# One projection for keys and queries, row copies by transfer, squares of the first norm on ScalarE, and a new order of the unit

## The chip, the cores and the metric

One core of a Trainium2 chip runs one program. The time is the device time in microseconds (us) of one execution, from its start to its end; the span of a profile goes from the first to the last instruction. The engines are TensorE (PE; its weight loads are shown apart as PEld), VectorE (DVE), ScalarE (ACT), GpSimd (POOL) and SyncE (SP), which mostly issues transfers. Each runs its own list of instructions in order, and they meet by semaphores. SBUF is the memory of 128 partitions that all engines read; PSUM, in eight banks, is where TensorE writes.

## What is computed

32 sequences of 256 tokens, 128 features wide, pass through a gated linear attention of 16 heads, a residual sum and a norm, then a mixture of 8 experts with 2 of them for each token, a residual sum and a norm:

```
q = x @ Wq;  k = x @ Wk * 4**-0.5;  v = x @ Wv;  gate = silu(x @ Wg + bg)
state = state * exp(log_sigmoid(x @ Wg1 @ Wg2) / 16) + k v^T        # scan over the 256 tokens
o = layernorm over each head of (q state)
x = layernorm(x + (gate * o) @ Wo)                                   # the first norm
top 2 of x @ gate_w.T, softmax of the two;  y = sum of w * (silu(x @ w1[e]) @ w2[e])
out = layernorm(x + y)
```

A head has 4 key and 8 value features, so keys and queries have 64 features, and every key feature meets 8 value features.

## The kernel before, in words

*Stage A* handles 8192 tokens in 16 units of 512 columns (`UNIT`). Features lie on partitions, tokens on columns, so the recurrence is VectorE's scan along the columns. The 16 x 4 x 8 states of a token are four groups (`G`) of 128 rows: in each, rows 0 to 63 and rows 64 to 127 hold the 64 key features for two of the 8 value features. That is why `ks` and `qs` hold keys and queries twice, in the lower and the upper 64 partitions: the weights `[Wk, Wk]` and `[Wq, Wq]` produce them twice, in a projection each (lines 648 to 662; each is 128x128 against 128x512).

For a unit, TensorE projects keys, decays, queries, gate inputs and four groups of values (line 646). ScalarE copies keys and queries out of PSUM (lines 471, 497), forms the softplus of the decays with three activations (456, 463, 465) and, after VectorE's log-sigmoid (873), its exponential (480); it also forms the gate between two table loads (487 to 491). VectorE multiplies keys with each group of values (882), scans (890) and multiplies with the queries (900). TensorE sums the heads with a centring matrix (686); ScalarE squares (503), VectorE sums over each head (906), ScalarE takes the root by logarithm and exponential (507, 509), VectorE scales (914). TensorE turns the result (642), VectorE applies the gate (924), and TensorE adds the output projection (710) to the residual (702) in two PSUM banks, two blocks of 128 tokens in each, beside the 8 expert logits of each token.

The first norm: VectorE takes statistics of four blocks (`layer_stats`, 932), aggregates them (`layer_aggr`, 940), ScalarE takes the root (`layer_root`), VectorE the shift (`layer_shift`, 947), and ScalarE applies scale and shift with 4 activations (`layer_apply`, 529). The logits' two largest are found by `top_logits` (959) and `top_experts` (968). From them come one-hot masks (975, 990), counts before each token by small matrix products (`positions`), slot numbers (1007, 1017), and GpSimd's 8 indirect transfers a unit, which scatter the rows to the experts' places in DRAM (415).

The order of the work is written out by hand, one list per engine, in functions named `body(s, k)`. Iteration `s` holds work of four units at once: the projections of unit `s+1`, the scans of unit `s`, heads and norm of `s-1`, routing of `s-2`. SP loads x for a unit, four units ahead, and at the start the constants, x of units 1 to 3, the first expert weights `w1` (2 MB) and the second `w2` (8 loads).

The first weights are split in two parts that TensorE takes in its faster format: ScalarE rounds (`split_lead`, 536; four instructions, in iterations 1 and 2), GpSimd subtracts (421; four of 128x1024).

*Stage B* runs 71 tiles of 256 rows of one expert each: SP loads rows, TensorE turns them (642), VectorE splits them (1084, 1086) and copies the tile's weights (1074, 1075), TensorE forms the hidden layer (791) and the output (806), ScalarE applies silu (586) and each row's weight (598), GpSimd scatters the result (434). VectorE also forms each row's weight and destination (`fields`, 1194 to 1203); for a tile four later they wait until the earlier one's rows have been given back. The first 45 tiles need the tokens of units 0 to 12 alone, and VectorE's table of tiles is made right behind stage A. *Stage C* adds the two experts' rows and takes the second norm.

Of the kernel before, what the change touches and what calls it, by code (L numbers as in the profile page):

```python
# [28 lines left out]
P = 128  # L29
# [94 lines left out]
SETUP = {"ident": P, "gate_w": E, "Wg1": 16, "Wv": D, "bg": 1}  # L124
OTHERS = {"center": G * P, "tri": 2 * P, "numbers": 4 * E, "WoT": D, "Wo": D, "Wo_gate": E}


def build(nc, x, projections, setup, others, Wg2, w1, w2, out):
    with ExitStack() as ctx:  # L129
# [26 lines left out]
        def columns(name, widths):  # L156
# [7 lines left out]
        setup_c, (idn, gw, wg1, wv_c, bgc) = columns("setup_c", SETUP)  # L164
        others_c, (cen, tri_f, iota_e, wot, wo, wogw) = columns("others_c", OTHERS)
        idn_gw = setup_c[:, 0:DE]
        wo_wogw = others_c[:, sum(OTHERS.values()) - DE:]
# [9 lines left out]
        WK, WQ, WG, WD, WV = range(5)  # L177
# [24 lines left out]
        st6 = sb("st6", [P, TL, 6])  # L202
        mv = sb("mv", [P, TL, 2])
        lln = sb("lln", [P, TL])
        lrs = sb("lrs", [P, TL])
        lsh = sb("lsh", [P, TL])
# [64 lines left out]
        k_ps, d_ps, q_ps, z_ps, v_ps = (sem(s) for s in ("k_ps", "d_ps", "q_ps", "z_ps", "v_ps"))  # L271
        k_sb, q_sb = sem("k_sb"), sem("q_sb")
        abs_sb, sexp_sb, sln_sb, lsd_sb, dec_sb, gate_sb = (
# [5 lines left out]
        lchain, lln_sb, lrs_sb, lsh_sb, y_sb = (  # L279
            sem(s) for s in ("lchain", "lln_sb", "lrs_sb", "lsh_sb", "y_sb"))  # L280
# [39 lines left out]
        def _(sp):  # L320
# [17 lines left out]
            steps(sp, XB, XB, UNITS, UNITS - 1, XB, load_x)  # L338
# [55 lines left out]
        def _(pool):  # L394
# [24 lines left out]
            for e in range(0, E, 2):  # L419
                pool.wait_ge(w1hi_sb, e // 2 + 1)  # L420
                nc.gpsimd.tensor_tensor(w1lo[:, e:e + 2, :], w1s[:, e:e + 2, :], w1hi[:, e:e + 2, :].bitcast(F32),  # L421
                                        ALU.subtract).then_inc(w1lo_sb, 1)
# [24 lines left out]
        def _(act):  # L447
# [10 lines left out]
            def softplus(s, k):  # L458
# [4 lines left out]
                nc.scalar.activation(soft[:], soft[:], ACT.Exp, scale=-1.0).then_inc(sexp_sb, 1)  # L463
                act.wait_ge(sexp_sb, s.n + 1)
# [28 lines left out]
            def copy_q(s, k):  # L493
                if has(k, 0, UNITS):
                    act.wait_ge(q_ps, s.n + 1)
                    wait(act, qst_sb, (s.n - 1) * G)
                    nc.scalar.activation(qs[:, s.par], qbank, ACT.Copy).then_inc(q_sb, 1)
# [18 lines left out]

            def layer_root(s, k):
                if has(k, 0, UNITS):
                    act.wait_ge(lchain, (s.n + 1) * 8)
                    wait(act, y_sb, s.n * TL)  # L520
                    root(mv[:, :, 1], lln[:], lrs[:], eps[:, 0:1], lln_sb, lrs_sb, s.n)

            def layer_apply(s, k):
# [3 lines left out]
                act.wait_ge(lsh_sb, s.n + 1)  # L527
                for t in range(TL):
                    nc.scalar.activation(yres[:, bass.ds(s.n * TL + t, 1), 0:D].rearrange("p a d -> p (a d)"),
                                         wbank[t], ACT.Identity, bias=lsh[:, t:t + 1], scale=lrs[:, t:t + 1]  # L530
# [16 lines left out]
            for stage in (copy_k, softplus_in, copy_q, softplus):  # L547
                stage(Step(0, 0, XB), 0)

            def body(s, k):  # L550
                k1, k2, kn = (None,) * 3 if k is None else (k - 1, k - 2, k + 1)
                row_fields(s - 2, k2)
# [757 lines left out]
```

## Time and profile before

| | us |
|---|---|
| three runs | 566.92, 568.74, 569.31 |
| median | 568.74 |
| the profiled execution | 568.34 |
| its span | 566.3 |

| engine | busy us | share of the span |
|---|---|---|
| PE | 503.4 | 89% |
| DVE | 430.1 | 76% |
| ACT | 329.2 | 58% |
| POOL | 315.9 | 56% |

Shares are means over three stages; stage A goes to about 252 us, stage B to about 512 us. The page cuts the span in 40 slices of 14.2 us; a digit is the busy share in tenths:

```profile
PE   4798899999999999966899999999999999993892
DVE  1789999999999999997676666666666666660695
ACT  1466666667777666643455555555555555553287
```

A timeline row has its start, its length, engine, line, operation, what it writes and reads, and how many instructions were merged; in brackets the engine's idle time before it and who ended it. Consecutive instructions of an engine overlap by some 0.1 us, so a step from start to start is shorter than the length.

### The profile page before, as it was taken

The page shows a single profiled execution, that of the slowest core. Times are in us where ns is not written, and L with a number is a line of the kernel's source. Part 1 is how long each engine was busy: PE and PEld are TensorE (multiplying, and loading weights), DVE is VectorE, ACT ScalarE, POOL GpSimd, SP SyncE. Part 2 cuts the span into 40 slices and gives each one's busy share as a digit, 9 for nine tenths or more (in the row PEclk, how much of TensorE's full clock was granted, in tenths as well). Part 3 has the DMA queues.
Part 4 walks back from the last instruction along what each step waited for, and adds up shares of the span by engine and source line. Part 5 has one row for each costly group of instructions (what it writes and reads, how often), then busy time and mean ns, then how long its engine had stood idle before and what let it go on. Part 6 is the DMA issues. An engine that isn't in the chain of part 4 may idle for free. (4 is left out here: it accounts for less than half of the span.)

```text
span 566.3 us, 13875 instructions
## 1 busy us (share of the span) xinstructions
PE 503.4 (89%) x3431; PEld 407.3 (72%) x3432; DVE 430.1 (76%) x1484; ACT 329.2 (58%) x746; POOL 315.9 (56%) x300
## 2 busy tenths in 40 slices
PE   4798899999999999966899999999999999993892
PEld 2265566666666666655899999999999999993330
DVE  1789999999999999997676666666666666660695
ACT  1466666667777666643455555555555555553287
POOL 0003788766566666656776666666666666664021
PEclk9999999999999999978799999999999999997797
DMA  8500122112111111113522222222222222211896
GB/s 275 168 9 12 39 62 63 57 59 62 47 56 56 56 52 39 40 38 84 156 86 75 80 75 79 81 79 75 75 81 75 75 71 76 74 51 49 303 346 193
DMA packets 41279, 49.96 MB, mean 88 GB/s; under 512 B 7039, under 2 KB 29828, under 8 KB 41248
## 3 DMA queue, kind: packets, MB, share of 16 engines
q1 hardware_dynamic: 32608, 32.60, 19.6%
q0 software_dynamic: 8640, 17.00, 9.1%
q8 instruction: 13, 0.21, 0.2%
q14 instruction: 18, 0.15, 0.1%
HBM read 27.19 MB, written 23.29 MB: 89 GB/s over the span
## 5 line engine op out<-in xcount | busy, mean ns | idle before, releaser
L434 POOL DMA_INDIRECT expert_out<-yo,fdst x142 | 150.5, 1060 | 87.4 <-ACT yo L598 64.3
L415 POOL DMA_INDIRECT expert_rows<-yres,slot x128 | 147.9, 1155 | 69.6 <-issue 37.0
L806 PE MATMUL ps<-w2s,kv 128*128 x1136 | 139.3, 276 | 0.0
L806 PEld LDWEIGHTS ps<-w2s,kv 128*128 128x128 f32 x1136 | 134.0, 193 | 0.0
L646 PE MATMUL ps<-xs,wx 128*128 128x512 f32 x256 | 124.8, 612 | 5.0 <-DVE kv L882 3.2
L791 PE MATMUL ps<-xb,state_r 128*128 128x256 f32 x852 | 119.7, 289 | 1.7 <-DVE state_r L1075 1.7
L791 PEld LDWEIGHTS ps<-xb,state_r 128*128 128x128 f32 x852 | 106.8, 191 | 1.9 <-issue 1.9
L598 ACT ACTIVATE yo<-ps,fw 128x128 f32<-128x128 f32 x142 | 44.5, 365 | 91.0 <-PE ps L806 91.0
L586 ACT ACTIVATE kv<-ps 128x512 f32<-128x512 f32 x142 | 84.9, 598 | 19.8 <-PE ps L791 5.2
L686 PEld LDWEIGHTS ps<-others_c,state 128*128 128x128 f32 x512 | 60.2, 197 | 28.3 <-DVE state L900 26.9
L890 DVE TENSOR_TENSOR_SCAN state<-dec,kv 128x512 f32<-128x512 f32 x64 | 77.6, 1213 | 0.7 <-ACT dec L480 0.3
L686 PE MATMUL ps<-others_c,state 128*128 128x128 f32 x512 | 63.2, 283 | 15.5 <-DVE state L900 14.5
L646 PEld LDWEIGHTS ps<-xs,wx 128*128 128x128 f32 x256 | 44.7, 194 | 43.2 <-issue 36.6
L1084 DVE CAST xb<-ps 128x256 fp32r<-128x256 f32 x71 | 30.1, 424 | 42.8 <-PE ps L642 42.7
L1074 DVE CAST state_r<-w1hi 128x512 fp32r x71 | 30.6, 431 | 29.7 <-issue 22.1
L882 DVE TENSOR_TENSOR kv<-ps,ks 128x512 f32<-128x512 f32 x64 | 42.1, 679 | 0.1
L900 DVE TENSOR_TENSOR state<-qs,state 128x512 f32<-128x512 f32 x64 | 40.4, 670 | 0.0
L421 POOL TENSOR_TENSOR w1lo<-w1s,w1hi 128x1024 fp32r<-128x1024 f32 x4 | 9.4, 2359 | 53.0 <-ACT w1hi L536 53.0
L471 ACT ACTIVATE ks<-ps 128x512 f32<-128x512 f32 x16 | 9.6, 597 | 45.0 <-PE ps L646 45.0
L1086 DVE TENSOR_TENSOR xb<-ps,xb 128x256 fp32r<-128x256 f32 x71 | 30.1, 424 | 2.4
L1075 DVE CAST state_r<-w1lo 128x512 fp32r x71 | 30.1, 423 | 0.0
L642 PE MATMUL ps<-setup_c,xl 128*128 128x128 f32 x142 | 27.2, 274 | 2.2 <-DMA xl<-expert_rows 1.7
(129 smaller groups left out, 598.5 us busy)
## 6 DMA issues: line engine op xcount, KB each, us to landing
xl<-expert_rows SPq DMA_DIRECT2D x71, 131.0 KB, 2.1
xs<-x SPq DMA_DIRECT2D x16, 256.0 KB
state<-expert_out SPq DMA_DIRECT2D x16, 256.0 KB, 4.9
w1s<-expert_out SPq DMA_DIRECT2D x16, 256.0 KB, 5.0
out<-yres SPq DMA_DIRECT2D x16, 256.0 KB, 3.2
expert_out<-yo,fdst POOLq DMA_INDIRECT x142, 2.3
w1s<-w SPq DMA_DIRECT2D x1, 2048.0 KB, 10.9
w2s<-w SPq DMA_DIRECT2D x8, 256.0 KB, 5.8
```

Source lines behind the costliest of these rows:

```text
L415: pool.indirect_dma_start(out=rows, out_offset=bass.IndirectOffsetOnAxis(ap=slot[:, s % 2, m:m + 1], axis=0), in_=yres[:, s * TL + t, :], ...
L434: pool.indirect_dma_start(out=ybuf, out_offset=bass.IndirectOffsetOnAxis(ap=fdst[:, s.of(RB), t:t + 1], axis=0), in_=yo[:, s.of(RB), t, :] ...
L586: nc.scalar.activation(hb[:, s.par, 2 * b:2 * b + 2, :].rearrange("p f t -> p (f t)"), ps[:, 2 * s.par + b, :], ACT.Silu).then_inc(h_sb, 1)
L598: nc.scalar.activation(yo[:, s.of(RB), t, :], ps[:, 5 + s.par, t * D:(t + 1) * D], ACT.Copy, scale=fw[:, s.of(RB), t:t + 1]).then_inc(yo_s ...
L646: nc.tensor.matmul(bank, wx[:, w, :], xs[:, s.of(XB)], start=True, stop=True).then_inc(done, 1)
L686: mm = nc.tensor.matmul(obank[:, t * P:(t + 1) * P], state[:, s.par, g, t * P:(t + 1) * P], cen[:, g, :], start=(g == 0), stop=(g == G - 1))
L791: mm = nc.tensor.matmul(ps[:, 2 * s.par + f // 2, (f % 2) * TS:(f % 2 + 1) * TS], wb1[:, s.par, a, f * P:(f + 1) * P], xb[:, s.par, b, :], ...
L806: mm = nc.tensor.matmul(ps[:, 5 + s.par, t * P:(t + 1) * P], hb[:, s.par, f, t * P:(t + 1) * P], w2s[:, bass.ds(e, 1), f, :].rearrange("p ...
L882: v.tensor_tensor(kv[:, g], vbank[g], ks[:, s.par], ALU.mult).then_inc(kv_sb, 1)
L890: v.tensor_tensor_scan(state[:, s.par, g], dec[:, s.par], kv[:, g], 0.0, ALU.mult, ALU.add).then_inc(scan_sb, 1)
L900: v.tensor_tensor(state[:, s.par, g], qs[:, s.par], state[:, s.par, g], ALU.mult).then_inc(qst_sb, 1)
L1074: v.tensor_copy(wb1[:, s.par, 0, :], w1hi[:, bass.ds(e, 1), :].rearrange("p a f -> p (a f)"))
```

## The change

- *Keys and queries.* One projection with `[Wk, Wq]` puts keys into rows 0 to 63 and queries into rows 64 to 127 of one PSUM bank. ScalarE copies each half to its place, and two transfers on SP's queue (`copy_rows`) copy keys to the upper and queries to the lower 64 partitions; VectorE waits for the transfers.
- *The first norm.* The mean is taken away by the matrices: the residual is added with `ident_cen`, the unit matrix less 1/128, and the output weights are centred at the start by TensorE. ScalarE squares each block with its sum (`squares`), the first two blocks last; VectorE's statistics, aggregation and shift are gone, and `layer_apply` is a scaled copy. VectorE finds the maxima in two halves (`top_two`), the second after ScalarE has squared the second bank.
- *Order.* All four lists `body` are new. `softplus` is cut in two.
- *The weights' split.* ScalarE's four roundings stand in iteration 0, and VectorE subtracts one pair of experts at the end of each of iterations 0 to 3; GpSimd's subtraction is gone.
- *SP's list.* `w1` is loaded ahead of x of units 1 to 3; `w2` in two halves behind the row copies of units 1 and 2.

```diff
-SETUP = {"ident": P, "gate_w": E, "Wg1": 16, "Wv": D, "bg": 1}
+SETUP = {"ident": P, "ident_cen": P, "gate_w": E, "Wg1": 16, "Wv": D, "bg": 1}
...
+            def copy_rows(s, k):
+                if not has(k, 0, UNITS):
+                    return
+                sp.wait_ge(k_sb, s.n + 1)
+                sp.dma_start(ks[HK:P, s.par, :], ks[0:HK, s.par, :]).then_inc(k_in[s.par], 16)
+                sp.wait_ge(q_sb, s.n + 1)
+                sp.dma_start(qs[0:HK, s.par, :], qs[HK:P, s.par, :]).then_inc(q_in[s.par], 16)
+
             load_x(Step(0, 0, XB), 0)
             for dst, src in CONSTS:
                 sp.dma_start(dst, src).then_inc(const_in, 16)
+            sp.dma_start(w1s[:], w1.rearrange("e d f -> d e f")).then_inc(w1_in, 16)
             for k in range(1, XB):
                 load_x(Step(0, k, XB), k)
-            sp.dma_start(w1s[:], w1.rearrange("e d f -> d e f")).then_inc(w1_in, 16)
-            for e in range(E):
-                sp.dma_start(w2s[:, e], w2[e].rearrange("(t p) d -> p t d", p=P)).then_inc(expert_in, 16)
+            copy_rows(Step(0, 0, XB), 0)
...
-            steps(sp, XB, XB, UNITS, UNITS - 1, XB, load_x)
+            for k in range(UNITS):
+                if k + 1 < UNITS:
+                    copy_rows(Step((k + 1) // XB, (k + 1) % XB, XB), k + 1)
+                if k < 2:
+                    for e in range(k * E // 2, (k + 1) * E // 2):
+                        sp.dma_start(w2s[:, e], w2[e].rearrange("(t p) d -> p t d", p=P)).then_inc(expert_in, 16)
+                if k >= 1 and k + XB - 1 < UNITS:
+                    load_x(Step((k + XB - 1) // XB, (k + XB - 1) % XB, XB), k + XB - 1)
... ScalarE
-                    nc.scalar.activation(ks[:, s.par], kbank, ACT.Copy, scale=DK ** -0.5).then_inc(k_sb, 1)
+                    nc.scalar.activation(ks[0:HK, s.par], qbank[0:HK, :], ACT.Copy, scale=DK ** -0.5).then_inc(k_sb, 1)
-                    nc.scalar.activation(qs[:, s.par], qbank, ACT.Copy).then_inc(q_sb, 1)
+                    nc.scalar.activation(qs[HK:P, s.par], qbank[HK:P, :], ACT.Copy).then_inc(q_sb, 1)
+            def squares(s, k, first):
+                if first == 2:
+                    act.wait_ge(wo_ps, s.n + 1)
+                    act.wait_ge(hss_sb, s.n + 1)
+                    wait(act, lln_sb, s.n)
+                else:
+                    act.wait_ge(rchain, s.n * 9 + 4)
+                for t in (first, first + 1):
+                    nc.scalar.activation(osq[:, t * P:(t + 1) * P], wbank[t], ACT.Square, scale=D ** -0.5,
+                                         accum_out=msq[:, t:t + 1]).then_inc(msq_sb, 1)
             def body(s, k):
-                row_fields(s - 2, k2)
                 decay_exp(s, k)
+                if k == 0:
+                    for e in range(0, E, 2):
+                        split_lead(e)
+                layer_apply(s - 2, k2)
                 square(s - 1, k1)
-                layer_apply(s - 2, k2)
+                row_fields(s - 2, k2)
                 head_root(s - 1, k1)
-                copy_k(s + 1, kn)
-                gates(s, k)
                 softplus_in(s + 1, kn)
+                gates(s, k)
+                softplus_exp(s + 1, kn)
+                copy_k(s + 1, kn)
+                squares(s - 1, k1, 2)
+                softplus_ln(s + 1, kn)
                 copy_q(s + 1, kn)
-                if k in (1, 2): ...
-                softplus(s + 1, kn)
+                squares(s - 1, k1, 0)
                 layer_root(s - 1, k1)
... TensorE
+            def keys_queries(s, k):
+                    pe.wait_ge(x_in[s.of(XB)], (s.turns(XB) + 1) * 16)
+                    wait(pe, kv_sb, (s.n - 1) * G + 3)
+                    project(s, qbank, WK, k_ps)
             def body(s, k):
                 values(s, k, 1); values(s, k, 2); values(s, k, 3)
-                residual(s - 1, k1)
-                keys(s + 1, kn)
+                decays(s + 1, kn)
                 positions(s - 2, k2)
                 turn_o(s - 1, k1)
-                decays(s + 1, kn)
+                residual(s - 1, k1)
+                keys_queries(s + 1, kn)
+                project_o(s - 1, k1)
                 values(s + 1, kn, 0)
-                queries(s + 1, kn)
-                project_o(s - 1, k1)
                 gate_inputs(s + 1, kn)
                 heads(s, k)
... VectorE
+            def split_rest(e):
+                dve.wait_ge(w1hi_sb, e // 2 + 1)
+                v.tensor_tensor(w1lo[:, e:e + 2, :], w1s[:, e:e + 2, :], w1hi[:, e:e + 2, :].bitcast(F32),
+                                ALU.subtract).then_inc(w1lo_sb, 1)
+            def top_two(s, k, first):
+                if first == 0:
+                    dve.wait_ge(wo_ps, s.n + 1)
+                else:
+                    dve.wait_ge(msq_sb, s.n * TL + 2)
+                for t in (first, first + 1):
+                    v.max(m8[:, t, :], lbank[t]).then_inc(rchain, 1)
+                dve.wait_ge(rchain, s.n * 9 + 2 * first + 2)
+                for t in (first, first + 1):
+                    v.max_index(i8[:, t, :], m8[:, t, :], lbank[t]).then_inc(rchain, 1)
             def body(s, k):            # the new list
+                log_sigmoid_d(s);  keys_values(s, 0);  one_hots(s - 2);  scan(s, 0);  masks(s - 2);  row_diff(s - 2)
+                product(s, 0);  head_sum(s - 1);  keys_values(s, 1);  keys_values(s, 2);  head_apply(s - 1);  scan(s, 1)
+                keys_values(s, 3);  product(s, 1);  apply_gate(s - 1);  scan(s, 2);  slot_terms(s - 2);  scan(s, 3)
+                product(s, 2);  slots(s - 2);  product(s, 3);  top_two(s - 1, 0);  mask_sums(s - 2);  top_two(s - 1, 2)
+                logit_diff(s - 1);  split_rest(2 * k) for k < 4
```

## Rows read from the trace of the kernel before

**Rows 1.** Windows: us, busy us of PE, PEld, DVE, ACT, POOL, granted clock, DMA share, GB/s
```profile
110.00:125.00 15.00, 14.01 (x79) 9.16 (x78) 15.00 (x46) 10.39 (x22) 9.79 (x10) 1.00 0.19 56
```
**Rows 2.** Timeline of VectorE over the turn from one unit to the next
```profile
102.76 1.86 DVE L900 TENSOR_TENSOR state<-qs,state 128x512 f32<-128x512 f32 x3
...
104.68 0.88 DVE L932 BATCH_NORM_STATS2 st<-ps 128x6 f32<-128x128 f32 x4
105.48 0.37 DVE L959 MAX8 m<-ps 128x8 f32<-128x8 f32 x4
105.77 0.35 DVE L940 BATCH_NORM_AGGREGATE mv<-st 128x2 f32<-128x6 f32 x4
106.05 0.09 DVE L968 MATCH_VALUE_LOAD i<-m,ps 128x8 f32 x1
...
106.70 0.68 DVE L873 SCALAR_TENSOR_TENSOR soft<-ps,soft 128x512 f32<-128x512 f32 x1
...
108.03 0.15 DVE L947 SCALAR_TENSOR_TENSOR lsh<-mv,lrs 128x4 f32<-128x4 f32 x1
108.15 1.23 DVE L890 TENSOR_TENSOR_SCAN state<-dec,kv 128x512 f32<-128x512 f32 x1
109.29 0.66 DVE L906 TENSOR_REDUCE hss<-osq 128x64 f32<-128x512 f32 x1
```
**Rows 3.** Timeline of TensorE and ScalarE in the same unit
```profile
104.68 3.84 PE L686 MATMUL ps<-others_c,state 128*128 128x128 f32 x32 [0.99 <-DVE state L900]
...
108.35 2.74 PE L646 MATMUL ps<-xs,wx 128*128 128x512 f32 x6
108.55 0.60 ACT L503 ACTIVATE osq<-ps 128x512 f32<-128x512 f32 x1 [0.51 <-PE ps L686]
...
113.79 1.28 ACT L487 ACT_TABLE_LOAD   x1
...
117.08 0.60 ACT L456 ACTIVATE soft<-ps 128x512 f32<-128x512 f32 x1
...
117.58 0.59 ACT L497 ACTIVATE qs<-ps 128x512 f32<-128x512 f32 x1
```
**Rows 4.** Timeline of ScalarE and VectorE: starts of units 0, 1 and 4
```profile
16.24 0.60 ACT L497 ACTIVATE qs<-ps 128x512 f32<-128x512 f32 x1 [2.19 <-PE ps L646]
...
29.99 0.69 DVE L873 SCALAR_TENSOR_TENSOR soft<-ps,soft 128x512 f32<-128x512 f32 x1 [1.74 <-ACT soft L465]
...
77.60 0.68 DVE L873 SCALAR_TENSOR_TENSOR soft<-ps,soft 128x512 f32<-128x512 f32 x1
```
**Rows 5.** Groups by line: busy us, mean ns of one, idle before and releasers
```profile
L598 ACT ACTIVATE yo<-ps,fw 128x128 f32<-128x128 f32 x142 | 44.5, 365 | 91.0 <-PE ps L806 91.0
...
L509 ACT ACTIVATE lrs<-lln 128x4 f32<-128x4 f32 x16 | 3.3, 206 | 0.5
...
L1222 DVE TENSOR_TENSOR state<-state,w1s 128x512 f32<-128x512 f32 x1 | 0.7, 692 | 13.8 <-DMA w1s<-expert_out 13.8
```
**Rows 6.** DMA issues: tensors, queue, count, KB each, median us from issue to landing
```profile
xl<-expert_rows SPq DMA_DIRECT2D x71, 131.0 KB, 2.1
...
expert_out<-yo,fdst POOLq DMA_INDIRECT x142, 2.3
...
expert_rows<-padrow SPq DMA_DIRECT2D x9, 131.0 KB, 4.0
```
**Rows 7.** Timeline of GpSimd and VectorE beside the first weights' split
```profile
42.76 4.68 POOL L421 TENSOR_TENSOR w1lo<-w1s,w1hi 128x1024 fp32r<-128x1024 f32 x2 [41.27 <-ACT w1hi L536]
...
44.24 0.91 DVE L969 TENSOR_TENSOR diff<-m 128x4 f32<-128x4 f32 x1
...
45.67 1.84 DVE L975 TENSOR_TENSOR oneh<-others_c,i 128x64 f32<-128x64 f32 x1
```
**Rows 8.** Timeline of GpSimd and VectorE in the first expert tiles
```profile
281.63 1.00 POOL L434 DMA_INDIRECT expert_out<-yo,fdst  x1 [0.30 <-issue]
...
286.97 0.17 DVE L1202 TENSOR_SCALAR fw<-fwd 128x2 f32<-128x2 f32 x1
```

More of the change, by code:

```diff
@@ L162, in columns @@
             return whole, parts
[L164 to L167, printed above, removed]
+        setup_c, (idn, _, gw, wg1, wv_c, bgc) = columns("setup_c", SETUP)
+        others_c, (cen, tri_f, iota_e, wot) = columns("others_c", OTHERS)
+        idn_gw = setup_c[:, P:P + DE]
+        wo_wogw = sb("wo_wogw", [P, DE])
         wv = wv_c.rearrange("p (g j h) -> p g j h", g=G, j=2)
@@ L269, in build @@
         wdec_ps = sem("wdec_ps")
-        k_ps, d_ps, q_ps, z_ps, v_ps = (sem(s) for s in ("k_ps", "d_ps", "q_ps", "z_ps", "v_ps"))
+        k_ps, d_ps, z_ps, v_ps = (sem(s) for s in ("k_ps", "d_ps", "z_ps", "v_ps"))
         k_sb, q_sb = sem("k_sb"), sem("q_sb")
+        k_in, q_in = ([sem(f"{n}_in{k}") for k in range(2)] for n in "kq")
         abs_sb, sexp_sb, sln_sb, lsd_sb, dec_sb, gate_sb = (
@@ L463, in softplus, with softplus_ln @@
                 nc.scalar.activation(soft[:], soft[:], ACT.Exp, scale=-1.0).then_inc(sexp_sb, 1)
+            def softplus_ln(s, k):
+                if not has(k, 0, UNITS):
+                    return
                 act.wait_ge(sexp_sb, s.n + 1)
@@ L546, in _ @@
             act.wait_ge(setup_dve, SET_UP)
-            for stage in (copy_k, softplus_in, copy_q, softplus):
+            for stage in (copy_k, copy_q, softplus_in, softplus_exp, softplus_ln):
                 stage(Step(0, 0, XB), 0)
@@ L572, in _ @@
             head_root(last, UNITS - 1)
+            squares(last, UNITS - 1, 2)
+            squares(last, UNITS - 1, 0)
             layer_root(last, UNITS - 1)
@@ L657, in decays @@
                     project(s, dbank, WD, d_ps)
-            def queries(s, k):
-                if has(k, 0, UNITS):
-                    wait(pe, kv_sb, (s.n - 1) * G + 3)
-                    project(s, qbank, WQ, q_ps)
             def gate_inputs(s, k):
@@ L743, in _ @@
             pe.wait_ge(setup_dve, SET_UP)
-            for stage in (keys, decays, gate_inputs, queries):
+            for stage in (keys_queries, decays, gate_inputs):
                 stage(Step(0, 0, XB), 0)
@@ L942, in layer_shift @@
-            def layer_shift(s, k):
-                if has(k, 0, UNITS):
-                    dve.wait_ge(lrs_sb, s.n + 1)
-                    wait(dve, y_sb, s.n * TL)
-                    v.scalar_tensor_tensor(out=lsh[:], in0=mv[:, :, 0], scalar=-1.0, in1=lrs[:],
-                                           op0=ALU.mult, op1=ALU.mult).then_inc(lsh_sb, 1)
-            def top_logits(s, k):
-                if not has(k, 0, UNITS):
-                    return
-                dve.wait_ge(wo_ps, s.n + 1)
-                wait(dve, diff_sb, s.n)
-                settle(dve)
-                for t in range(TL):
-                    v.max(m8[:, t, :], lbank[t]).then_inc(rchain, 1)
@@ L961, in top_experts @@
-            def top_experts(s, k):
-                if not has(k, 0, UNITS):
-                    return
-                dve.wait_ge(rchain, s.n * 9 + TL)
-                wait(dve, ef_sb, s.n)
-                settle(dve)
-                for t in range(TL):
-                    v.max_index(i8[:, t, :], m8[:, t, :], lbank[t]).then_inc(rchain, 1)
-                v.tensor_tensor(diff[:], m8[:, :, 1], m8[:, :, 0], ALU.subtract).then_inc(diff_sb, 1)
+                if first == 0:
+                    dve.wait_ge(wo_ps, s.n + 1)
+                    wait(dve, diff_sb, s.n)
+                    wait(dve, ef_sb, s.n)
+                else:
+                    dve.wait_ge(msq_sb, s.n * TL + 2)
```

115 lines of the change are left out of this document (49 added, 66 removed).

## The prediction

> **What bounds the kernel now.** I read the 40 slices of the page first. They show three stages: sixteen units of 512 tokens up to about 252 us, the expert tiles until about 512 us, the sums after that. The change lies in the units, so the table of windows comes next: in 15 us of units VectorE is busy for 15.00, TensorE for 14.01 at the full granted clock, ScalarE for 10.39, GpSimd for 9.79 [rows 1]. VectorE has no gap. The timeline of one unit then shows what its time consists of [rows 2], and the same unit on the other two engines who waits for whom [rows 3]: TensorE idles 0.99 us before the head sums, until VectorE's last product. The chain of waits ends in the closing sums and says nothing of the units. From the start of unit 4 (77.60) to that of unit 6 (106.70), 29.10 us, a unit takes 14.55 [rows 2, 4]. The tiles behind are bound by TensorE whatever the units do, so a gain in the units should arrive at the end.
>
> **The change part by part.** I count from start to start, since neighbours overlap.
>
> *Removed from VectorE.* Four statistics step 105.48 - 104.68 = 0.80 us, four aggregations 106.05 - 105.77 = 0.28, the shift 108.15 - 108.03 = 0.12 [rows 2]: 1.20 a unit.
>
> *Added to VectorE.* The index search now follows its maxima at once, twice a unit; before, the aggregations stood between and hid the result's delay. Bounds: 0, and one whole row each, 0.37 [rows 2]. I take 0.1 each, about what remains of a short maximum behind its step. VectorE's own work is then 14.55 - 1.20 + 0.20 = 13.55.
>
> *The new order.* A unit's last product starts at 102.76 + 2 x 0.595 = 103.95 (three products of one step, last one 0.67 long). From there the head sums start 0.73 later, the square on ScalarE 3.87 after them, it takes 0.60 and hands over in 0.1: the head reduction can start 5.30 after the product [rows 2, 3]. Before, VectorE reached it at 109.29, 5.34 after, so it waited for nothing. From there to the next unit's last product were 103.95 + 14.55 - 109.29 = 9.21; the new order moves one product (0.59) and two small instructions (0.2 together, each at most the shift's step nearly) ahead of it: 8.42. Last product to last product is at least 5.30 + 8.42 = 13.72. That chain, not VectorE's sum, is the longest afterwards, and 0.17 of the saving turns into a wait at the head reduction.
>
> *ScalarE* gets four squares with a sum each. A 128x128 activation with one scale has 0.365 in the tiles; what the sum adds no row shows. Lower bound for one square: 0.27, which is 0.365 less the 0.1 by which neighbours on ScalarE overlap (117.58 - 117.08 = 0.50 for one of 0.60) [rows 3, 5]; upper: 0.365 plus another small instruction of 0.206, 0.57 [rows 5]. I take 0.45, nearer the upper end, as the sum has to be written out. Does it matter? Count from a unit's last product at 0. Head sums from 0.73, the next projections 3.67 behind (104.68 to 108.35); three take 2.74, so four 3.65; ScalarE's absolute value can start at 8.05. That is 0.60 and a hand-over, 0.62; gate and two tables 117.08 - 113.79 = 3.29; then exponential, key copy, logarithm, query copy with steps of about 0.5 (the copies keep their 512 columns on half the rows, so their time): 14.0 with the two first squares still to add [rows 3]. The last two squares wait besides for the first half of VectorE's maxima, 1.2 after the unit's last product (0.6 for it, 0.5 for them, 0.1 to hand over); with a unit of 13.75, as will come out, at 14.95. With 0.45 a square both come to 14.9, the squares end at 15.8, the root takes 0.6, and the next decay exponential starts at 16.4; VectorE's log-sigmoid, which it needs, starts 106.70 - 103.95 = 2.75 after the last product before, now 2.75 - 1.08 + 0.2 = 1.9, and is ready at 13.75 + 1.9 + 0.7 = 16.35 [rows 2]. So the two meet. With 0.57 the exponential starts at 16.9, VectorE's first scan waits for its 0.73, and with 1.92 (scan, product, two small ones) to the head reduction two units take 16.9 + 0.73 + 1.92 + 8.42 = 27.97, 14.0 each. With 0.27 nothing is late. I take 13.75 a unit, just above the 13.72.
>
> The Trainium skill speaks against this part: in "ScalarE: Activation LUTs", section "Rules for kernel authors", it wants multiplications and additions on VectorE rather than ScalarE. Its section "What ACT_TABLE_LOAD costs" puts an activation without pointer operands at 186 ns + 0.833 ns an element, with an overlap of 93 ns; for 128 elements that is an estimate of about 0.2 a step without the sum, and with it the chain through ScalarE would be 0.4 us clear and a unit 13.72. By the rule the move would cost what rival 1 says or more; by the windows ScalarE has over 4 us of idle time in 15 and VectorE none [rows 1], and I go by them.
>
> *The projection for queries* is dropped: a third of 2.74, 0.9 of TensorE's time, which ended in waiting 0.99 for VectorE [rows 3]. I count nothing; were that idle time gone by the new order, it would be worth up to 0.9 a unit.
>
> *The row transfers.* Keys and queries now go through a 128 KB copy on SP's queue. Price by the rows for such a size: 2.1 us for the tiles' rows, 4.0 for the pad rows under heavier traffic [rows 6]; I take 2.1. The key copy ends at 8.05 + 0.62 + 3.29 + 1.1 = 13.1, and its rows are there at 15.2; VectorE's first key product, the first to wait for them, comes at 13.75 + 1.9 + 0.6 = 16.25, with every scan and product of the unit queued behind it. One us of cover for the keys, more for the queries, whose product comes after the first scan. On SP the x load behind a pair waits for a unit long past, and the loads of the second weights, four behind each of two pairs, have a whole unit to be issued in. At 4.0 the cover is gone: two units take 13.1 + 4.0 + 0.73 (to the scan) + 1.92 + 8.42 = 28.2, 14.1 each.
>
> *The weights' split.* On GpSimd two pairs of passes ran, each pair 4.68 long, and beside each VectorE's two small instructions with both operands in SBUF stretched from about 0.2 to 0.91 and 1.84 (first pair shown): 2.0 to 2.4 lost a pair, 4.3 in all [rows 7]. Now VectorE does four of 1024 columns: half that width is 0.692, some 0.6 by steps, so 1.1 each, one in each of units 0 to 3 [rows 5]. Unit 0 ended in 1.74 of idle time [rows 4], which hides one; three remain, 3.4. GpSimd scatters earlier for it.
>
> *Start.* ScalarE's copy of the first queries waited 2.19 for its own projection and held up the exponential behind it [rows 4]; now it stands right behind the keys. Against that, the first key rows queue behind the 2 MB of weights. I take 2.0 us at the start of unit 1, bounds 0 and 3.
>
> *Sum.* Units 1 to 3 took 77.60 - 29.99 = 47.61. New: unit 1 has no older rows to place, 13.75 - 0.7 + 1.1 = 14.2; units 2 and 3 are bound by VectorE, 13.55 + 1.1 each: 43.5, so 4.0 gained. With the start 6.0. Units 4 to 15: 12 x (14.55 - 13.75) = 9.6. The last unit's tail loses the statistics but waits for squares: 0.3. Against it, the slot numbers come some 2 us later in a unit, so GpSimd's last scatters end about 3 later relative to the tiles; it first gives a tile back at 281.63, in two halves of 1.3, the last of which lands 2.3 later, at 286.5; VectorE needs that for the fifth tile at 286.97, with the next tile's rows and weights queued behind [rows 6, 8]. VectorE would be 2.5 late, and works about half of that ahead of TensorE: 0.8 lost (0 to 2). Total 6.0 + 9.6 + 0.3 - 0.8 = 15.1. The profiled execution took 568.34 (span 566.3), so 553.2; the median of the runs shown is 0.4 above it, so **553.5**.
>
> **The rivals.**
> 1. ScalarE becomes the bound: squares of 0.57 or more, 14.0 a unit: 3 us less gain, 556.5. For it: both chains meet within 0.1. Against: ScalarE's many idle waits.
> 2. The row copies land late. At 4.0 a unit takes 14.1: 557.7. On the other side, slower than before: the copies share the DMA engines with GpSimd's scatters, and if rows land after 7 us the first key product of every unit waits, a unit takes (13.1 + 7 + 11.07)/2 = 15.6, and 12 x 1.05 = 12.6 are lost against some 5.5 left: 576. It decides from about 5.8 us of landing. For it: the 4.0 of the pad rows. Against: DMA is busy for 0.19 in these windows [rows 1]. "DMA: Bandwidth & Descriptors" of the Trainium skill, section "Issuing engines are not separate DMA queues", says that all issuers share the same engines; rows of the unit stage cannot show yet what that costs here.
> 3. The hand-overs are shorter than I priced them, a unit takes VectorE's own 13.55, and the start gives 3: 12 x 1.0 + 7 + 0.3 - 0.8 = 18.5, 550.
> 4. The change does not do what it says: the first rows stuck behind the weights cost the start its 2 us, and the subtractions on VectorE 1.5 more than those on GpSimd did: 557.
>
> **How the numbers follow.** The forecast (548 to 556 its own range) has 0.50, ScalarE 0.15, copies at 4.0 or so 0.08, rival 3 0.12, rival 4 0.05; landing near 5.8, no change, 0.03; slower 0.07. A run can tell about 0.5% (2.8 us) from no change. Faster: 0.90, same 0.03, slower 0.07. For 8 in 10 the range runs from rival 3's far side to beyond rivals 1, 2 and 4: 547.5 to 560.
>
> **What would show it.** Log-sigmoids 13.6 to 13.9 apart from unit 4 on; VectorE idle 0.1 to 0.2 before the head reduction, released by ScalarE; the squares 0.4 to 0.5 apart; rows landing in about 2.1 and no wait of the first key product; unit 4 starting near 71.6; the two small instructions at 0.2 again; the tiles' stage as long as before within 1 us. Wrong would be a unit of 14.3 or more, a first key product released by a DMA in every unit, or a tile stage that stretches by what the units gave.

## The result and the profile after

The changed kernel takes 559.93 us (median of 4 runs, 558.97 to 561.98), against 568.13 for the kernel before beside it (4 runs): a ratio of 0.9868, 95% interval 0.9845 to 0.9892. That is 1.3% faster, clear of the scatter and in the direction of the forecast, and just inside the range, which ends at 560; but the gain is 8.2 us where 15.2 was forecast. The profiled execution took 559.73 (span 557.9), 8.6 below the one before.

A table from the log-sigmoids of the two traces and the first matrix products of the expert tiles says where (us; forecast from the sum of the prediction):

| stretch | before | after | gained | forecast |
|---|---|---|---|---|
| up to the start of unit 1 | 29.99 | 27.12 | 2.87 | 2.0 |
| units 1 to 3 | 47.61 | 47.22 | 0.39 | 4.1 |
| units 4 to 14, 11 of them | 159.92 | 156.61 | 3.31 | 8.8 |
| start of unit 15 to that of tile 8 | 60.32 | 60.03 | 0.29 | 0.3 |
| the other 62 tiles | 211.61 | 209.75 | 1.86 | 0 |

Units and tiles are counted from 0, and a unit starts with VectorE's log-sigmoid. The rows of the kernel after for the ends of these stretches:
```profile
27.12 0.68 DVE L904 SCALAR_TENSOR_TENSOR soft<-ps,soft 128x512 f32<-128x512 f32 x1
...
74.34 0.68 DVE L904 SCALAR_TENSOR_TENSOR soft<-ps,soft 128x512 f32<-128x512 f32 x1
...
230.95 0.68 DVE L904 SCALAR_TENSOR_TENSOR soft<-ps,soft 128x512 f32<-128x512 f32 x1
...
290.98 1.63 PE L822 MATMUL ps<-xb,state_r 128*128 128x256 f32 x12
```
The second executions of both kernels, further down, gain 1.0, 1.7, 3.2, 2.7 and 1.9 in the same five stretches. So units 4 to 14 and the 62 tiles repeat; units 1 to 3 had a low clock once, told below; and the first stretch and the one from unit 15 to tile 8 change by some 2 us from one pair of executions to the other.

A steady unit takes 14.24 in place of 14.54; 13.75 was forecast. The window that answers to [rows 1], same columns, of the kernel after:
```profile
110.00:125.00 15.00, 13.89 (x82) 9.10 (x82) 14.66 (x37) 11.48 (x29) 8.84 (x9) 1.00 0.26 72
```
VectorE has gaps now, 0.34 in 15 us. Its timeline (start, duration, engine, line, operation, in brackets the idle time before and its releaser) at the turn from unit 4 to unit 5 shows where; it answers to [rows 2]:
```profile
86.79 0.24 DVE L975 MAX8 m<-ps 128x8 f32<-128x8 f32 x2
87.17 0.09 DVE L979 MATCH_VALUE_LOAD i<-m,ps 128x8 f32 x1
...
87.47 0.20 DVE L1015 TENSOR_REDUCE mask<-mask 128x8 bf16<-128x40 bf16 x1
87.59 0.23 DVE L975 MAX8 m<-ps 128x8 f32<-128x8 f32 x2
87.98 0.09 DVE L979 MATCH_VALUE_LOAD i<-m,ps 128x8 f32 x1 [0.15 <-DVE m L975]
...
88.20 0.17 DVE L979 FIND_INDEX8 i<-m,ps 128x8 uint32<-128x8 f32 x1
88.40 0.17 DVE L985 TENSOR_TENSOR diff<-m 128x4 f32<-128x4 f32 x1
88.50 0.69 DVE L904 SCALAR_TENSOR_TENSOR soft<-ps,soft 128x512 f32<-128x512 f32 x1
```
From the first maximum to the log-sigmoid pass 1.71 us here, and 1.86 in the mean of units 4 to 14. The prediction has the log-sigmoid 1.9 after the start of the last product and puts that product at 0.6, which leaves 1.30 for this stretch and 12.45 of the 13.75 for all the rest of the unit. The rest, log-sigmoid to first maximum, took 12.36 to 12.46 in every one of these units. So the loss sits in these fourteen instructions: each pair of searches starts 0.38 or 0.39 after its first maximum, although two maxima step only 0.15, and the difference starts 0.20 after the last search.

ScalarE in the same unit, the squares on both sides of the logarithm:
```profile
85.22 0.26 ACT L542 ACTIVATE osq<-ps 128x128 f32<-128x128 f32 x1
85.37 0.19 ACT L542 ACTIVATION_READ_ACCUMULATOR osq<-ps 128x1 f32 x1
85.47 0.26 ACT L542 ACTIVATE osq<-ps 128x128 f32<-128x128 f32 x1
...
87.59 0.28 ACT L542 ACTIVATE osq<-ps 128x128 f32<-128x128 f32 x1 [0.63 <-DVE i L979]
...
89.22 0.63 ACT L495 ACTIVATE dec<-soft 128x510 f32<-128x510 f32 x1 [0.44 <-DVE soft L904]
```
A square is two instructions, but the next follows 0.25 behind it (0.45 forecast). ScalarE waits 0.63 and 0.44 for VectorE: it doesn't pace the unit. The row copies, as DMA issues (tensors, queue, count, KB, median us to landing):
```profile
ks<-ks SPq DMA_DIRECT2D x16, 128.0 KB, 2.2
qs<-qs SPq DMA_DIRECT2D x16, 128.0 KB, 2.2
```
Only units 0 and 1 waited for one, 0.46 and 0.42; no later unit did.

Unit 1 lost 2.4 us to the forecast, 16.57 for 14.2. The first heads on TensorE and VectorE's wait for the square behind them:
```profile
26.12 5.46 PE L718 MATMUL ps<-others_c,state 128*128 128x128 f32 x32 [1.41 <-DVE state L937]
...
32.25 0.69 DVE L943 TENSOR_REDUCE hss<-osq 128x64 f32<-128x512 f32 x1 [1.29 <-ACT osq L517]
```
and the window around (columns as in [rows 1], the third from the end is the granted clock):
```profile
25.00:30.00 5.00, 3.88 (x20) 3.88 (x21) 4.55 (x6) 2.70 (x5) 0.00 (x0) 0.66 0.41 104
```
TensorE had idled 1.41 before. The mean granted clock of this stretch is 0.66, with 0.50 from 26.5 to 29.8, the lower of the two levels of 1.2 and 2.4 GHz; the heads took 5.46 for 3.84 [rows 3].

In the first tiles TensorE waits for the rows of the fifth tile, GpSimd gives its first tile back, and VectorE waits in the fifth tile until that has landed, as the prediction reckoned:
```profile
271.04 0.44 PE L676 MATMUL ps<-setup_c,xl 128*128 128x128 f32 x2 [3.52 <-DMA xl<-expert_rows]
...
277.23 1.00 POOL L444 DMA_INDIRECT expert_out<-yo,fdst  x1 [0.31 <-ACT yo L632]
...
281.05 0.17 DVE L1215 TENSOR_SCALAR fw<-fwd 128x2 f32<-128x2 f32 x1 [1.91 <-DMA expert_out<-yo,fdst]
```
Against 281.63 before [rows 8], 277.23 is 4.40 sooner, while unit 15 had started 6.57 sooner: GpSimd fell 2.2 back, 3 forecast. VectorE's wait is 1.91, 2.5 forecast, and the four tiles 4 to 7 take 14.73, 1.2 more than four plain ones of 3.39; 0.8 was forecast. In the second execution VectorE's wait is 0.82 and the loss 0.2. The rows of the fifth tile are another matter: SP issues their load behind eight transfers of pad rows, and TensorE waited for them in the kernel before too (1.72).

### The profile page after: what moved, and what is told of

It reads as the page before. It is cut to its first block and busy times, and to the rows that moved or that the text cites. A ratio compares the mean times of both kernels' runs of the same rounds, so it can differ in the third digit from the quotient of the medians.

```text
span 557.9 us, 13826 instructions
## 1 busy us (share of the span) xinstructions
PE 488.6 (88%) x3399; PEld 394.2 (71%) x3400; DVE 418.5 (75%) x1344; ACT 339.6 (61%) x874; POOL 291.6 (52%) x296
## 3 DMA queue, kind: packets, MB, share of 16 engines
HBM read 27.12 MB, written 23.29 MB: 90 GB/s over the span
## 5 line engine op out<-in xcount | busy, mean ns | idle before, releaser
L429 POOL DMA_INDIRECT expert_rows<-yres,slot x128 | 132.8, 1038 | 142.6 <-issue 92.0
L822 PE MATMUL ps<-xb,state_r 128*128 128x256 f32 x852 | 116.2, 285 | 2.7 <-DVE state_r L1091 1.8
L680 PE MATMUL ps<-xs,wx 128*128 128x512 f32 x224 | 109.0, 609 | 6.8 <-DVE kv L919 5.2
L822 PEld LDWEIGHTS ps<-xb,state_r 128*128 128x128 f32 x852 | 103.8, 189 | 3.1 <-issue 3.1
L718 PEld LDWEIGHTS ps<-others_c,state 128*128 128x128 f32 x512 | 61.6, 201 | 27.2 <-DVE state L937 24.4
L718 PE MATMUL ps<-others_c,state 128*128 128x128 f32 x512 | 64.6, 287 | 14.6 <-DVE state L937 14.6
L680 PEld LDWEIGHTS ps<-xs,wx 128*128 128x128 f32 x224 | 38.5, 193 | 45.1 <-issue 25.1
L937 DVE TENSOR_TENSOR state<-qs,state 128x512 f32<-128x512 f32 x64 | 43.3, 679 | 0.2
L877 PE MATMUL ps<-state,setup_c 128*128 128x512 f32 x30 | 16.9, 645 | 12.2 <-DMA w1s<-expert_out 12.0
L542 ACT ACTIVATE osq<-ps 128x128 f32<-128x128 f32 x64 | 16.8, 267 | 17.7 <-DVE i L979 11.6
```

What stands on the lines that cost most here:

```text
L429: pool.indirect_dma_start(out=rows, out_offset=bass.IndirectOffsetOnAxis(ap=slot[:, s % 2, m:m + 1], axis=0), in_=yres[:, s * TL + t, :], ...
L680: nc.tensor.matmul(bank, wx[:, w, :], xs[:, s.of(XB)], start=True, stop=True).then_inc(done, 1)
L718: mm = nc.tensor.matmul(obank[:, t * P:(t + 1) * P], state[:, s.par, g, t * P:(t + 1) * P], cen[:, g, :], start=(g == 0), stop=(g == G - 1))
L822: mm = nc.tensor.matmul(ps[:, 2 * s.par + f // 2, (f % 2) * TS:(f % 2 + 1) * TS], wb1[:, s.par, a, f * P:(f + 1) * P], xb[:, s.par, b, :], ...
L937: v.tensor_tensor(state[:, s.par, g], qs[:, s.par], state[:, s.par, g], ALU.mult).then_inc(qst_sb, 1)
```

## The experiments

Times are medians; the kernel before took 568.28 beside the first four, 568.58 beside the next four.

**The maxima together.** Both halves become one, and ScalarE's last two squares wait for the first two searches of the four:
```
-                    act.wait_ge(rchain, s.n * 9 + 4)
+                    act.wait_ge(rchain, s.n * 9 + 6)
...
-                top_two(s - 1, k1, 0)
+                top_max(s - 1, k1)      # four maxima, after the first two squares
                 mask_sums(s - 2, k2)
-                top_two(s - 1, k1, 2)
+                top_find(s - 1, k1)     # four searches
```


> The kernel after, with the four maxima in one run, the mask sums behind them, and then the four index searches; the squares of the first block's heads wait for the first two searches instead of sitting behind the first pair. Theory: what is missing from the forecast is the stretch from the first maxima to the next log-sigmoid, 1.86 us in the mean where 1.30 was forecast, because each index search waits twice for the maxima just issued on its own engine. With the mask sums in between neither search waits: that stretch should come to about 1.3 us, the mean of units 4 to 14 to 13.6 to 13.8 us from 14.24, and the total to 6 to 7 us less than the kernel after (553 to 554 us). Rival, that ScalarE's and TensorE's chain paces the unit and VectorE's waits only sit in its slack: the units stay at 14.1 to 14.3 us, the waits turn up elsewhere on VectorE, and the total stays within 1 us of the kernel after.

555.48 us (5 runs, 555.25 to 555.89), 0.9768 of before, 0.9749 to 0.9786. The turn from unit 9 to unit 10:
```profile
153.56 0.38 DVE L971 MAX8 m<-ps 128x8 f32<-128x8 f32 x4
153.86 0.20 DVE L1017 TENSOR_REDUCE mask<-mask 128x8 bf16<-128x40 bf16 x1
154.12 0.09 DVE L981 MATCH_VALUE_LOAD i<-m,ps 128x8 f32 x1
...
154.92 0.69 DVE L904 SCALAR_TENSOR_TENSOR soft<-ps,soft 128x512 f32<-128x512 f32 x1
```
The stretch is 1.36, units 4 to 14 have a mean of 13.83 and a shortest of 13.71: the forecast unit is there once the hand-over has gone, and VectorE is busy for 14.89 of the 15 us from 110 to 125. The rival falls. The total misses the expectation by 2 us: unit 15 starts 6.9 sooner than in the kernel after, tile 8 only 4.5 (286.48 for 290.98). The fifth tile shows why:
```profile
274.92 0.17 DVE L1217 TENSOR_SCALAR fw<-fwd 128x2 f32<-128x2 f32 x1 [3.41 <-DMA expert_out<-yo,fdst]
```
VectorE waits longer for GpSimd's first tile, TensorE stands 2.54 behind it, and then works at a granted clock of 0.50 from 279 to 282: tiles 4 to 7 take 18.05, 4.5 more than four plain ones.

**Four waits instead of two.**
```
                 for t in (first, first + 1):
                     v.max(m8[:, t, :], lbank[t]).then_inc(rchain, 1)
-                dve.wait_ge(rchain, s.n * 9 + 2 * first + 2)
-                settle(dve)
-                for t in (first, first + 1):
+                    dve.wait_ge(rchain, s.n * 9 + 2 * t + 1)
+                    settle(dve)
                     v.max_index(i8[:, t, :], m8[:, t, :], lbank[t]).then_inc(rchain, 1)
```


> The kernel after, with each maximum followed at once by its own index search: four waits of VectorE for its own result in a unit instead of two, nothing else changed. Theory that such a wait costs about 0.25 us of the unit's length: units 4 to 14 lengthen by 0.4 to 0.6 us from 14.24, the total by 6 to 9 us. Rival, that VectorE has slack at this place: the units stay within 0.1 us and the total within 1.5 us.

564.59 us (5 runs, 563.57 to 568.51), 0.9924 (0.99 to 0.9948). Three of the four waits at the end of unit 5:
```profile
102.29 0.09 DVE L978 MATCH_VALUE_LOAD i<-m,ps 128x8 f32 x1 [0.15 <-DVE m L975]
...
102.75 0.09 DVE L978 MATCH_VALUE_LOAD i<-m,ps 128x8 f32 x1 [0.15 <-DVE m L975]
...
103.40 0.09 DVE L978 MATCH_VALUE_LOAD i<-m,ps 128x8 f32 x1 [0.15 <-DVE m L975]
```
Units 4 to 14 take 14.69, 0.45 more than after and 0.86 more than with the maxima together. The stretch at the end of a plain unit goes 1.36, 1.72, 2.27 for no, two and four waits. That the profile brackets only 0.15 each hides part of it: the wait also ends the overlap of neighbours (a maximum of 0.15 is followed by the next after 0.08). The total rose by 4.7 in the median, below the 6 expected.

**TensorE kept busy in unit 0.** Three projections into a bank that nothing reads, ahead of the units, of the key decays and of the first heads (the three calls are left out here):
```
+            def filler():
+                nc.tensor.matmul(tbank, wx[:, WK, :], xs[:, 0], start=True, stop=True)
```


> The kernel after, with three more projections on TensorE in the first unit, whose result is not used: one ahead of the units, one ahead of the first key decays, one ahead of the first heads. Theory that unit 1's 16.57 us (14.2 forecast) come from the granted clock of 0.88 between 21 and 35 us, under which the first unit's heads took 5.46 us in place of 3.84: with TensorE kept busy before them the heads take 3.8 to 4.0 us, the log-sigmoid of unit 2 comes about 1.5 us sooner, and the total is 1 to 2 us less. Rival, that the clock falls for another reason, or that the fillers delay the first unit by their own length: the heads stay above 5 us or the log-sigmoid of unit 1 comes later, and the total stays within 0.7 us or rises.

559.55 us (5 runs, 558.39 to 560.1), 0.9838 (0.9817 to 0.9859): the same as after. Unit 1 took 15.30, as the theory has it. But the next run takes the credit away.

**The kernel after, and the kernel before, once more.** One profiled execution of each, nothing changed.

> The kernel after once more, unchanged, for a second profiled execution. Theory that two things in its first profile belong to that execution and not to the change: the granted clock of 0.66 in 25 to 30 us, which stretched the first heads to 5.46 us and unit 1 to 16.57 us, and the tiles' period of 3.387 us against 3.414 before. Then unit 1 takes 15.2 to 15.4 here, and the period may be either of 3.39 and 3.42; units 4 to 14 stay at 14.2 to 14.3. Rival, that the change causes both: 16.4 to 16.7 and 3.387 again.

558.54 us. The heads of this second execution, and the window:
```profile
26.55 3.84 PE L718 MATMUL ps<-others_c,state 128*128 128x128 f32 x32 [1.41 <-DVE state L937]
```
```profile
25.00:30.00 5.00, 3.60 (x31) 3.45 (x31) 4.55 (x7) 3.12 (x6) 0.00 (x0) 1.00 0.30 75
```
The same idle time before the heads, the full clock, and unit 1 in 15.20. So the low clock belonged to that execution, not to the change; of the other kernels without fillers only the one with the split on GpSimd had it in this stretch. It made unit 1 longer by 1.4 us; the fillers mended nothing that was there in general. Units 4 to 14 took 14.25 again.

> The kernel before once more, unchanged, for a second profiled execution. Theory that the tiles' period varies from execution to execution: either of 3.39 and 3.42 us can appear. Rival, that it belongs to the kernel: 3.414 again.

569.07 us. The tiles' period was 3.42 again, and 3.39 again in the second execution of after: between two executions of either kernel it did not change, as the rival has it. It was 3.39 in five of the other kernels and 3.42 in three (four waits, squares back, split on GpSimd), though the code of the tiles is the same in all; the profiled executions of the first two of these lay 3.9 and 2.9 above their medians, so there it may yet vary. Twelve matrix products of a tile took 1.66 or 1.63. Over the 62 tiles that is the 1.9 us of the table, which the prediction knew nothing of; its cause stays open.

**Slot numbers sooner.**
```
                 keys_values(s, k, 3)
+                slot_terms(s - 2, k2)
...
                 product(s, k, 1)
+                slots(s - 2, k2)
                 apply_gate(s - 1, k1)
                 scan(s, k, 2)
-                slot_terms(s - 2, k2)
...
                 scan(s, k, 3)
                 product(s, k, 2)
-                slots(s - 2, k2)
```


> The kernel after, with VectorE's slot terms and slots of the unit before last moved ahead, right behind the last key and value scans' inputs and ahead of the gate, so that GpSimd's scatters of the unit can start some 2 us sooner. Theory that the first hidden tiles lose 1.4 us (0.8 forecast) because GpSimd ends the last units' scatters late: tile 6 no longer waits and the total is 0.5 to 1.5 us less, if VectorE's own order costs nothing. Rival, that what is moved ahead delays the products of the unit, on which ScalarE's heads hang: the units lengthen by 0.1 to 0.3 us and the total rises by 1 to 4 us.

557.09 us (5 runs, 556.67 to 559.32), 0.9809 (0.9786 to 0.9832): 2.8 less than after, where 0.5 to 1.5 was expected. Units 4 to 14 stay at 14.24, so the rival falls. GpSimd's first tile given back, for 277.23 in the kernel after:
```profile
273.33 1.00 POOL L444 DMA_INDIRECT expert_out<-yo,fdst  x1 [0.30 <-issue]
```
That is 3.9 sooner, with unit 15 only 1.2 sooner. VectorE's wait in the fifth tile shrinks to 0.23 (0.48 in the sixth), and tiles 4 to 7 take 13.55, four plain periods. Tile 8 begins at 287.84, 1.8 before the second execution of after and 3.1 before the first. Unit 15 accounts for 0.4 and 1.2 of that, tiles 4 to 7 for 0.2 and 1.2. The remaining 1.2 and 0.7 lie between unit 15 and tile 4, a stretch that differs by 1.9 between the two executions of the kernel before; that they are the scatters' is not shown.

**Both edits.**

> Both edits in one kernel: the four maxima ahead of the mask sums and the searches behind them, and the slot terms and slots moved ahead of the gate. Theory that the two losses are separate (VectorE's waits for its own maxima in every unit; GpSimd's late scatters, which hold up the first tiles): the gains add up. Alone they gave 559.93 - 555.48 = 4.45 us and 559.93 - 557.09 = 2.84 us, so 552.6, and up to 1.5 us better still, since the kernel with the maxima together gave back 2.4 us in the first tiles; units 4 to 14 at 13.8, the first tiles without a stretch over 5 us but those that wait for rows. Rival, that both gains come from one slack: 554.5 to 556.

552.94 us (5 runs, 552.15 to 554.88), 0.9729 of before (0.9708 to 0.975), the fastest of all: the two gains add up, 7.0 of 7.3. Units 4 to 14 take 13.84, VectorE does not wait in the fifth tile, tiles 4 to 7 take 13.54, and tile 8 begins at 284.60.

**The squares back on VectorE**, with the maxima together; ScalarE's squares are gone:
```
+                mask_sums(s - 2, k2)
+                layer_stats(s - 1, k1)
                 top_max(s - 1, k1)
-                mask_sums(s - 2, k2)
+                layer_aggr(s - 1, k1)
                 top_find(s - 1, k1)
```


> The kernel with the maxima together, but with the first norm's statistics back on VectorE: four statistics ahead of the maxima, four aggregations between maxima and searches, and no squares on ScalarE; the order of everything else, the one projection and the row copies stay. Theory that a unit is as long as VectorE's own work: 0.80 and 0.28 come back, the mask sums no longer needed as cover, and units 4 to 14 take 14.7 to 14.9 us in place of 13.8; the total is 12 to 16 us above 555.5. Rival, that the new order and the one projection shorten the chain through TensorE and ScalarE and the squares only fill: units below 14.3 us, total below 563.

568.14 us (10 runs, 566.95 to 571.03), 0.9995 of before (0.998 to 1.0009). The end of unit 5:
```profile
101.77 0.88 DVE L972 BATCH_NORM_STATS2 st<-ps 128x6 f32<-128x128 f32 x4
102.57 0.37 DVE L954 MAX8 m<-ps 128x8 f32<-128x8 f32 x4
102.86 0.36 DVE L981 BATCH_NORM_AGGREGATE mv<-st 128x2 f32<-128x6 f32 x4
103.16 0.09 DVE L964 MATCH_VALUE_LOAD i<-m,ps 128x8 f32 x1
```
Units 4 to 14 take 14.74, 0.91 more than with the squares on ScalarE, and tile 8 comes 12.8 later. With everything else of the change in place, the kernel is as slow as before: in the units, the squares are the gain. Without them a steady unit is even 0.20 longer than before (14.74 for 14.54); what the other edits give, they give ahead of unit 4, which starts at 74.50 (77.60 and 76.12 in the two executions of the kernel before).

**A third projection again**, with the maxima together, in the place of the one dropped (`times` is 2 for the first values alone):
```
+                    if times == 2:
+                        nc.tensor.matmul(vbank[g], wx[:, WV + g, :], xs[:, s.of(XB)], start=True, stop=True)
                     project(s, vbank[g], WV + g, v_ps)
```


> The kernel with the maxima together, with a third projection a unit again: the first values' projection is done twice, where the queries' projection stood, so TensorE has 0.9 us more a unit. Theory that the dropped projection is worth next to nothing, as TensorE idles 0.78 us before the heads: units 4 to 14 rise by 0 to 0.2 us from 13.8 and the total by 0 to 3 us. Rival, that what comes out of TensorE behind it (the gate's inputs, and ScalarE's chain behind them) is what sets the unit: plus 0.5 to 0.9 a unit, total plus 6 to 12 us.

554.58 us (4 runs, 554.19 to 556.81), 0.9765 (0.974 to 0.9789); units 4 to 14 at 13.83 as without. The heads of unit 9, with the maxima together alone and then with the third projection:
```profile
153.69 3.84 PE L718 MATMUL ps<-others_c,state 128*128 128x128 f32 x32 [0.78 <-DVE state L937]
```
```profile
154.57 3.84 PE L720 MATMUL ps<-others_c,state 128*128 128x128 f32 x32
```
The projection has eaten TensorE's wait of 0.78 and no more. The dropped one was worth nothing. In the first tiles this execution, with the same list on VectorE and GpSimd, waited 2.19 in the fifth tile, the clock stayed at 1.00, and tiles 4 to 7 took 15.02 where the one before took 18.05.

**The weights' split back on GpSimd**, with the maxima together; the four subtractions leave VectorE's order and stand ahead of GpSimd's scatters.

> The kernel with the maxima together, with the four subtractions of the weights' split back on GpSimd, ahead of its scatters. Theory that GpSimd's passes stretch VectorE's small instructions beside them by about 2 us a pair: units 0 to 3 lose the four steps of 1.13 and gain some 4 us of stretched instructions, total 0 to 2 us above 555.5, part of it by later scatters. Rival, that the stretching came from the older order alone: units 1 to 3 take 13.8, log-sigmoid of unit 4 comes 3.4 us sooner, total 2 to 3.5 us less.

561.49 us (4 runs, 560.13 to 562.35), 0.9869 (0.9849 to 0.9889): 6.0 more than with the maxima together alone, both expectations missed. GpSimd's passes and VectorE's products beside them:
```profile
17.50 11.57 POOL L435 TENSOR_TENSOR w1lo<-w1s,w1hi 128x1024 fp32r<-128x1024 f32 x4 [16.01 <-ACT w1hi L569]
...
18.29 2.59 DVE L941 TENSOR_TENSOR state<-qs,state 128x512 f32<-128x512 f32 x1
...
24.10 0.66 DVE L923 TENSOR_TENSOR kv<-ps,ks 128x512 f32<-128x512 f32 x1
24.68 2.19 DVE L941 TENSOR_TENSOR state<-qs,state 128x512 f32<-128x512 f32 x1
```
and the window behind the middle of them:
```profile
25.00:30.00 5.00, 3.59 (x4) 0.99 (x4) 5.00 (x2) 3.80 (x6) 4.07 (x2) 0.50 0.11 26
```
The passes fall into unit 0 here, beside scans and products with both inputs in SBUF: one of 0.69 takes 2.59. Unit 0 takes 17.25 for 12.25, TensorE idles, its clock falls to 0.50, and unit 1 takes 16.57 (14.95 without) with 3.06 of waiting for the square. Units 2 and 3 get back what the subtractions cost there (13.71 and 13.83 for 14.84 and 14.83). Another 2.1 of the profiled difference is the tiles' period of 3.42 for 3.39, whose cause is open. The price of a pass on GpSimd is not its own: it depends on what VectorE does beside it.

The Trainium skill says so in "SBUF — State Buffer", section "SBUF: two separate sides": an instruction of VectorE with two inputs in SBUF and one of GpSimd that reads SBUF exclude each other, for the whole instruction. The trace agrees: 0.66 for the product with an input in PSUM, 2.59 and 2.19 for those without.

## Why the prediction was right in direction and too large in size

The step that failed is "Added to VectorE": the index search behind its maxima at once, twice, priced 0.1 each, 0.2 a unit. Without these waits units 4 to 14 are 0.41 shorter (14.24 to 13.83), with twice as many 0.45 longer; so they cost at least 0.41, twice the price, although the forecast's upper bound of 0.37 each would have covered it. In the stretch of a plain unit that makes 1.72 for 1.30. The difference of the logits, which now waits for the last search (0.20 behind it), has no term in the sum; in the trace of before the same pair stands 0.08 apart:
```profile
106.55 0.17 DVE L968 FIND_INDEX8 i<-m,ps 128x8 uint32<-128x8 f32 x1
106.63 0.15 DVE L969 TENSOR_TENSOR diff<-m 128x4 f32<-128x4 f32 x1
```
Stalls of 0.2 to 0.4 in some units, which the profile puts down to "issue" and whose cause is open, bring the mean to 1.86. What had stood between maxima and search before, the aggregations, was taken out by the same change. The prediction named the cover and then priced its loss by what is left of a maximum behind its step, which no row shows.

With that term the path failed too. The prediction made a chain of 13.72, through the head sums and the square to the head reduction, the longest, and VectorE's own work 13.55. In units 4 to 14 of the kernel after the head reduction never waits: VectorE's own list is the longest, with 14.24. The rest of the unit, 12.45 forecast and 12.36 to 12.46 measured, agrees in part by luck, since the forecast has 0.17 of waiting at the head reduction in it that did not come. With the maxima together the chain is close: the square ends at 144.44 and the head reduction starts at 144.57.

That 559.93 still lies inside a range that ends at 560 is luck as well: the tiles gave 1.9 that no term of the sum had. Most of the signs failed: 14.24 for 13.6 to 13.9, no wait at the head reduction, the squares 0.25 apart for 0.4 to 0.5, unit 4 at 74.34 for 71.6, the tiles' stage shorter by more than 1 us.

In the first pair of profiled executions 8.6 stand against 15.1, so 6.5 are missing. The hand-over took 4.5 of them in units 4 to 14 and 1.3 in units 1 to 3 (45.88 us in the second execution of after, 44.61 with the maxima together); the low clock of the one execution another 1.3. Without all that the units are still longer than forecast by 1.1 (44.61 for 43.5; 0.42 of it the wait for the key rows in unit 1, where the 0.7 that the prediction takes off for older rows did not show: 14.95, against 14.84 in units 2 and 3) and 0.8 (11 times 13.83 for 13.75). Together 9.0; against it the tiles gave 1.9, and the start 0.9 more: 6.2 net. In the second pair 10.5 are gained: the start gives 1.0 less than forecast, and the stretch from unit 15 to tile 8 2.4 more. A slip of 0.1 stands in the last sum: 553.2 and 0.4 make 553.6.

Right were these. VectorE's removed work: 1.20 forecast with the shift, 0.91 measured for statistics and aggregations (1.08 forecast for them), since the aggregations of the reversed kernel, 0.30 from their start to the first search, stand where the other kernel spends 0.26 between mask sums and search. The projection: 0 forecast, 0 measured. The row copies: 2.1 forecast, 2.2 measured, no wait in a steady unit; rival 2 did not come. The subtractions: 1.1 each, 1.13 measured.

The squares were overpriced, 0.45 for 0.25, though the forecast's own lower bound of 0.27 was near, so rival 1 was never near; ScalarE waits for VectorE twice at the turn of a unit.

The lateness of GpSimd was named in the right place, with the right mechanism and about the right size: 0.8 forecast, 1.2 and 0.2 measured in tiles 4 to 7 of the two executions, and nothing left of it with the slot numbers sooner. It grows as the units shorten: 4.5 and 1.5 in the two executions with the maxima together.

## What to carry to other kernels

When a change takes instructions out from between a producer and a consumer on one engine, look what latency they covered, and put other work of that engine there: grouping the four maxima gave 4.5 us and cost nothing. An instruction moved to an engine with idle time is worth what it frees on the bound one (0.91 of 1.08 here), and the other edits of the same change may be worth little without it: undo them one at a time. Once the units shorten, see who has to keep up behind them: with the grouped maxima VectorE waited 3.41 and 2.19 in the fifth tile for what GpSimd gives back, and tiles 4 to 7 lost 4.5 and 1.5 us; with GpSimd fed sooner they lost nothing. Before an early stretch is compared, take a second execution: these differ by up to 2 us where the steady units agree within 0.01.

## What the runs showed of the hardware

An activation with a sum issues a second instruction to read it (0.19 us), but a pair steps only 0.25. The granted clock in the first heads differed between two executions of the same kernel (0.66 and 1.00 in 25 to 30 us) with the same 1.41 us of idle time before them. In the first tiles of the kernel with the maxima together the granted clock was 0.50 from 279 to 282 behind 2.54 us of idle time, and tile 6 took 5.00 us; in the one with the third projection it stayed at 1.00 behind 1.24 of idle time, and tile 6 took 3.37. And the same tile code ran at two periods, 3.39 and 3.42 us, by a cause that no run found.
